# Two attentions' first loads: constants counted with their image, the row constant in two transfers, the second layer's values last

### What does this kernel compute?

```
x = x + _L0_conv_ref(_gn(x), ...)      # first layer
    scores = einsum('bnqe,bnke->bnqk', q, k_cat) * scale
    scores = where(mask_cat, scores, NEG_INF); attn = softmax(scores)
    o = einsum('bnqk,bnke->bnqe', attn, v_cat);  return o @ out_w.T + out_b
x = x + _L1_conv_ref(_gn(x), ...)      # second layer
    attn = einsum('bqd,bkd->bqk', q, k) + rel_h[..., None] + rel_w[..., None, :]
    out = einsum('bqk,bkd->bqd', softmax(attn), v);  ... out @ proj_w.T + proj_b
```

### What does the change do?

Both attentions lose `consts_in`. The constants of an image are counted on the semaphores of that image's own loads (`max_in[par]`, `main_in[par]`), whose targets grow by `MAX_CONSTS` and `MAIN_CONSTS`. The row constant is loaded in two transfers, its 96 rows and its last row, right behind `ident`, and counted on `first_in`. The main constants of image 0 stand ahead of `load_main(0, 0)`; those of image 1 are issued inside stage 0, ahead of that stage's `load_main`. In layer 0 the early `place_rows(0, 0, False)` stands ahead of `load_max(0, 1)`, and the wait for the next stage's `max_in` stands behind the first step's scores. In layer 1 the values leave `load_main`: `load_values` is issued last, has semaphores of its own, and PE waits for them ahead of a stage's first product with values. Two clearing semaphores of layer 1 become one.

```diff
-    FIRST = 16 * (3 if local else 2)
-    CONSTS = 16 * (1 + (2 * 3 + 2 if local else 2 + 1))
-    MAIN = 16 * (8 if local else 9)
+    FIRST = 16 * 3
+    MAX_CONSTS = 16 * (2 if local else 1)
+    MAIN_CONSTS = 16 * (3 if local else 1)
...
+            def main_consts(par):
+                sp.dma_start(k_a[96:128, par, 0:keys_n], dram[f"one_a{layer}"][:, 0:keys_n]).then_inc(main_in[par], 16)
+                if local:
+                    sp.dma_start(q_a[96:128, par], dram["mask_a"]).then_inc(main_in[par], 16)
+                    sp.dma_start(q_b[0:2 * SIDE, par], dram["mask_b"]).then_inc(main_in[par], 16)
...
             load_max(0, 0)
-            max_consts(0, first_in)
+            max_consts(0)
             sp.dma_start(ident[:, :], dram["ident"]).then_inc(first_in, 16)
+            sp.dma_start(k_b[0:M_ROW], dram[f"one_b{layer}"][0:M_ROW]).then_inc(first_in, 16)
+            sp.dma_start(k_b[M_ROW:B_ROWS], dram[f"one_b{layer}"][M_ROW:B_ROWS]).then_inc(first_in, 16)
+            main_consts(0)
             load_main(0, 0)
-            sp.dma_start(k_b[:, :, :], dram[f"one_b{layer}"]).then_inc(consts_in, 16)
-            for par in range(2):
...
+            place_rows(0, 0, False)
             load_max(0, 1)
-            max_consts(1, consts_in)
-            place_rows(0, 0, False)
+            max_consts(1)
...
+                if is_first(n):
+                    main_consts(1)
...
-                pe.wait_ge(main_in[b], (h + 1) * MAIN)
-                if not is_last(n):
-                    pe.wait_ge(max_in[1 - b], (h + 1 + b) * MAX)
+                pe.wait_ge(main_in[b], (h + 1) * MAIN + MAIN_CONSTS)
...
+                    if k == 0 and not is_last(n):
+                        pe.wait_ge(max_in[1 - b], (h + 1 + b) * MAX + MAX_CONSTS)
...
-            pe.wait_ge(consts_in, CONSTS)
```

In `attention_full` the same is done, and besides:

```diff
+            def load_values(h, b):
+                own = dram["values1"][b * TILES:(b + 1) * TILES, :, bass.ds(h, 1)].rearrange("t p o n -> p t (o n)")
+                sp.dma_start(v[:, b], own).then_inc(values_in[b], 16)
...
             load_main(0, 0)
+            load_values(0, 0)
...
+                    if is_first(n):
+                        max_consts(1)
+                        main_consts(1)
                     load_max(h + b, 1 - b)
                     load_main(h + b, 1 - b)
+                    load_values(h + b, 1 - b)
...
+                if p == 0:
+                    pe.wait_ge(values_in[b], 16 * (n // B + 1))
```

More of the change, by code:

```diff
@@ L786, in attention @@
     first_in = sem(f"first_in{layer}")
-    consts_in = sem(f"consts_in{layer}")
     padded = sem(f"padded{layer}")
@@ L847, in _, with max_consts @@
         def _(sp):
-            def max_consts(par, done):
-                sp.dma_start(k_m[32:128, par], dram[f"one_m{layer}"][:, 0:keys_n]).then_inc(done, 16)
+            def max_consts(par):
+                sp.dma_start(k_m[32:128, par], dram[f"one_m{layer}"][:, 0:keys_n]).then_inc(max_in[par], 16)
                 if local:
-                    sp.dma_start(q_m[32:128, par], dram["mask_m"]).then_inc(done, 16)
+                    sp.dma_start(q_m[32:128, par], dram["mask_m"]).then_inc(max_in[par], 16)
+            def main_consts(par):
[3 more added lines that the diff above has]
+                    sp.dma_start(q_b[0:2 * SIDE, par], dram["mask_b"]).then_inc(main_in[par], 16)
             def load_main(h, b):
@@ L1074, in _ @@
             pe.wait_ge(first_in, FIRST)
-            pe.wait_ge(max_in[0], MAX)
+            pe.wait_ge(max_in[0], MAX + MAX_CONSTS)
             for u in range(NA):
@@ L1564, in attention_full @@
     first_in = sem("ffirst_in")
-    zeros_ready = sem("fzeros_ready")
-    consts_in = sem("fconsts_in")
+    values_in = [sem(f"fvalues_in_{i}") for i in range(2)]
     main_in = [sem(f"fmain_in_{i}") for i in range(2)]
@@ L1578, in attention_full @@
     lead_ready = sem("flead_ready")
-    neg_clear = sem("fneg_clear")
+    cleared = sem("fcleared")
     neg_ready = sem("fneg_ready")
@@ L1587, in attention_full @@
     result_out = [sem(f"fresult_out_{i}") for i in range(2)]
-    FIRST = 16 * 2
-    CONSTS = 16 * (1 + 2 + 1)
-    MAIN = 16 * 9
+    FIRST = 16 * 3
+    MAIN = 16 * 8
+    MAX_CONSTS = 16
+    MAIN_CONSTS = 16
     MAX = 16 * 4
@@ L1684, in _ @@
             load_max(0, 0)
-            max_consts(0, first_in)
+            max_consts(0)
             sp.dma_start(ident[:, :], dram["ident"]).then_inc(first_in, 16)
+            sp.dma_start(k_b[0:M_ROW], dram["one_b1"][0:M_ROW]).then_inc(first_in, 16)
+            sp.dma_start(k_b[M_ROW:B_ROWS], dram["one_b1"][M_ROW:B_ROWS]).then_inc(first_in, 16)
+            main_consts(0)
             load_main(0, 0)
[L1688 to L1691, removed]
+            load_values(0, 0)
             def stage(h, b):
@@ L1974, in add_parts @@
                                         ALU.add).then_inc(sum_ready, 1)
-            dve.wait_ge(neg_clear, 1)
+            dve.wait_ge(cleared, 2)
             for m in range(AHEAD):
@@ L2003, in _ @@
         def _(pool):
-            nc.gpsimd.memset(neg_max[:, :, :], 0.0).then_inc(neg_clear, 1)
-            nc.gpsimd.memset(zeros[:, :], 0.0).then_inc(zeros_ready, 1)
+            nc.gpsimd.memset(neg_max[:, :, :], 0.0).then_inc(cleared, 1)
+            nc.gpsimd.memset(zeros[:, :], 0.0).then_inc(cleared, 1)
             def rivals(h, b):
-                pool.wait_ge(max_in[b], (h + 1) * MAX)
+                pool.wait_ge(max_in[b], (h + 1) * MAX + MAX_CONSTS)
                 ours = k_m[0:D, b, RIVALS]
```

15 lines of the change are left out of this document (5 added, 10 removed).

### What did one profiled run look like?

The page is one execution under the profiler, slowest core; times in us unless marked ns, Lnnn a source line. Parts: engine busy times, 40 slices in busy tenths (PEclk is TensorE's granted clock), DMA queues, the critical chain, the costliest instruction groups (busy, mean ns, idle before and its releaser), DMA issues. The chain is left out here.

```text
span 3050.5 us, 83697 instructions
## 1 busy us (share of the span) xinstructions
PE 2799.7 (92%) x33912; PEld 1865.2 (61%) x33912; DVE 2432.8 (80%) x5303; ACT 2029.2 (67%) x3870; POOL 1802.7 (59%) x1498
## 2 busy tenths in 40 slices
PE   3895999997869994999999999999999999999988
PEld 2453777775434541666666666666666666666655
DVE  6754888886666653999899999998999999999976
ACT  3332676776444441777777777777777777777776
POOL 3453555554520052777777777777777777777774
PEclk9997999998979996999999999999999999999999
DMA  3325565565717777133233222223332222222215
GB/s 150 152 106 124 143 143 139 143 142 149 255 51 209 219 189 151 28 63 58 55 66 59 55 54 54 54 54 85 85 85 54 54 55 54 54 54 54 55 41 164
DMA packets 220805, 301.96 MB, mean 99 GB/s; under 512 B 134779, under 2 KB 168661, under 8 KB 216085
## 3 DMA queue, kind: packets, MB, share of 16 engines
q1 hardware_dynamic: 218116, 289.43, 39.2%
q0 software_dynamic: 2304, 7.19, 0.7%
HBM read 196.56 MB, written 92.64 MB: 95 GB/s over the span
## 5 line engine op out<-in xcount | busy, mean ns | idle before, releaser
L1933 POOL TENSOR_TENSOR fprob_low<-fprob 128x768 f16<-128x768 f32 x864 | 1252.2, 1471 | 503.3 <-ACT fprob L1889 503.3
L1889 ACT ACTIVATE fprob<-fscores 128x768 f32<-128x768 f32 x1296 | 1048.5, 809 | 260.9 <-PE fscores L1766 220.1
L1954 DVE TENSOR_REDUCE fpart_max<-fmax_acc 128x1 f32<-128x384 f32 x1728 | 919.0, 557 | 194.5 <-PE fmax_acc L1737 155.5
L1737 PE MATMUL fmax_acc<-fk_m,fq_m 128*128 128x384 f16 x2592 | 845.4, 327 | 28.0 <-DMA fident<-in_ident 24.8
L1764 PE MATMUL fscores<-fq_a,fk_a 128*128 128x384 f16 x2592 | 841.6, 325 | 16.7 <-DMA fk_m<-in_one_m 16.7
L1766 PE MATMUL fscores<-fq_b,fk_b 97*128 97x384 f16 x2592 | 846.9, 327 | 0.0
L1791 PE MATMUL fout_acc<-fv,fprob 128*128 128x65 f16 x7776 | 610.0, 191 | 4.4 <-POOL fprob_low L1933 3.5
L1792 PE MATMUL fout_acc<-fv,fprob_low 128*128 128x33 f16 x7776 | 592.9, 178 | 0.6 <-issue 0.6
L1791 PEld LDWEIGHTS fout_acc<-fv,fprob 128*128 128x128 bf16 x7776 | 540.7, 97 | 83.4 <-POOL fprob_low L1933 5.6
L1792 PEld LDWEIGHTS fout_acc<-fv,fprob_low 128*128 128x128 f16 x7776 | 486.0, 96 | 77.0
L1933 DVE TENSOR_TENSOR fprob_low<-fprob 128x768 f16<-128x768 f32 x432 | 436.6, 1011 | 6.9 <-ACT fprob L1889 6.9
(11 more groups left out here) (145 smaller groups left out, 4318.8 us busy)
## 6 DMA issues: line engine op xcount, KB each, us to landing
q_a<-q_hi SPq DMA_DIRECT2D x48, 432.0 KB, 5.9
fq_a<-q_hi SPq DMA_DIRECT2D x48, 432.0 KB, 8.0
q_a<-q_lo SPq DMA_DIRECT2D x24, 432.0 KB, 7.6
row_bias<-bias_slot SPq DMA_DIRECT2D x48, 216.0 KB, 4.7
col_bias<-bias_slot SPq DMA_DIRECT2D x72, 144.0 KB, 5.2
fq_a<-q_lo SPq DMA_DIRECT2D x24, 432.0 KB, 8.6
fq_a<-col_bias SPq DMA_DIRECT2D x24, 432.0 KB, 16.8
fq_b<-row_bias SPq DMA_DIRECT2D x24, 432.0 KB, 5.7
```

The source lines that it names most:

```text
L1737: nc.tensor.matmul(max_acc[:, piece_bank(g, u, j), 0:PIECE], q_m[:, b, tile * 128:(tile + 1) * 128], k_m[:, b, piece * PIECE:(piece + 1) * ...
L1889: nc.scalar.activation(prob[:, (n * STEPS + k) % RING, :].rearrange("p (j n) -> p j n", j=2), scores[:, 2 * (k % 2):2 * (k % 2) + 2, 0:UNI ...
L1933: engine.tensor_tensor(prob_low[:, slot, :], prob[:, slot, :], prob[:, slot, :].bitcast(BF16)[:, 1::2], ALU.subtract).then_inc(done, 1)
L1954: nc.vector.reduce_max(part_max[:, u % 2, j // PIECES, j % PIECES:j % PIECES + 1], max_acc[:, piece_bank(g, u, j), 0:PIECE], axis=AX.X).th ...
```

### What were the times without the change?

| what | value |
|---|---|
| median of the runs | 3047.97 us (3045.14 to 3052.37) |
| the profiled execution | 3052.34 us, its span 3050.5 us |
| TensorE busy in the span | 2799.7 us (92%) |
| VectorE, ScalarE, GpSimd busy | 2432.8, 2029.2, 1802.7 us |
| attention of layer 0 | from about 241 to 740 us |
| attention of layer 1 | from about 1164 to 2970 us |

### What happened to the run time?

The edit saved 0.93% of the run time.

| | before | changed |
|---|---|---|
| median of the runs beside each other, us | 3049.03 (4 runs, 3045.14 to 3052.37) | 3020.72 (4 runs, 3018.31 to 3023.65) |
| ratio, 95% interval | | 0.9907 (0.9894 to 0.9920) |
| profiled execution and its span | 3052.34, 3050.5 | 3018.31, 3016.3 |

The change saves 28.3 us; 25.8 were forecast (3022), and the time lies in the range of 3014 to 3031. Run again twice, the changed kernel took 3023.23 and 3021.32 us beside 3055.61 and 3048.09 for the kernel before.

A forecast was written before the change was run, and what follows sets the result against it. PE was taken to bound the kernel, so idle time saved at the layers' starts is kept: 9.9 us in layer 0 plus 15.9 in layer 1, 25.8 off the median 3047.97, gives 3022 us, range 3014 to 3031.

The forecast's parts named there:

- The one engine: Both layers' starts: one DMA engine carries the whole 97-row constant, 173.8 KB, delaying later transfers; 96 rows would use sixteen.
- rival B: Both starts: the 96 rows still ride one engine, 12.8 us; gains together 9 us, time 3039; 4 in 100.
- Steps 1 to 3: Layer 0's start: first scores at 265.0, stage 1's first maximum product at 269.9, 11.8 us earlier than before.
- the tail: Layer 0's start: 2.7 us added to loads' landing beyond bytes at 217 GB/s, read from the old order's last main load.
- Step 4: Layer 0's stage 1: image 1's constants delay its main loads; start at 288.6, gain 9.9 us, bounds 7.5 to 11.8.
- the 1.7 us that I had allowed for the clock: Both layers' starts: the clock's rise after idle taken as 0, with 1.7 us either way.
- Step 5: Layer 0 from stage 1 on: old order, wait later and its loads a stage early; gain nothing.
- Step 6: Layer 1's start: row constant ahead of the maxima costs 0.8 us, unhidden; maxima end at 1192.0.
- Step 7: Layer 1's first scores follow the maxima directly at 1192.0, main data landing by 1191.5; gain 15.9 us.
- Step 8: Layer 1's values, loaded last, land between 1191.3 and 1200.3, needed at 1197.8; no stall, bound 2.5 us.
- The sum: Whole kernel: 9.9 us from layer 0 and 15.9 from layer 1, together 25.8 us; time 3022.

The follow-up runs named there:

- e1: Kernel before, with only the row constant split into 96 rows and one row, nothing moved; 3030.12 us beside 3050.69, ratio 0.9928.
- e2: Changed kernel with the row constant whole again, one transfer of 97 rows at its new place; 3040.75 us, ratio 0.9967.
- e8: Changed kernel with layer 0's wait for the next stage's maximum loads back ahead of each stage's first scores; 3035.20 us, ratio 0.9939.
- e7: Changed kernel with column bias in three transfers, row constant counted on main loads, layer 0's image 1 constants copied on chip; 3009.67 us, ratio 0.9857.
- e9: Changed kernel with layer 0's wait for the next maximum loads back ahead of the scores in stages 1 to 22 only; 3028.90 us.
- e5: Changed kernel with layer 1's column bias for the maximum products loaded in three transfers of 16 rows; 3018.03 us, ratio 0.9883.
- e4: Changed kernel with the row constant's two transfers counted on image 0's main loads semaphore, place in the queue kept; 3024.89 us, one execution.
- e3: Changed kernel with layer 1's values back among the main loads, ahead of the bias rows; 3022.83 us, ratio 0.9908.

### Why was the prediction right, and where not?

**The one engine (its first part, and rival B).** Right. Reading 22 GB/s at a share of 0.06 as the 173.8 KB of the row constant told the cause, and e1 and e2 confirm it from both sides: the split alone brings 20.6 of 28.3 us; without it the new order gains 10. The rule of the Trainium skill that the prediction cites held in both halves: with 97 rows the share fell to 0.06, with 96 rows and one it stayed at 0.85 up to 272 us (e1). With the split, the rest of the change is worth the difference of two ratios, 0.9928 and 0.9907, some 6 us. The place of the wait alone costs more than that in e8. So what else was reordered brings nothing in the whole time that these runs can show, though e8's first product with values in layer 1 comes 35.4 us behind the first issue for e1's 37.4.

**Steps 1 to 3, layer 0's first scores.** Forecast at 265.0, 250.1 for the maxima and 269.9 for the first maximum product of stage 1; measured 264.21, 250.48 and 268.73. The gain at that product, 281.69 - 268.73 = 13.0 us, is 1.2 more than the 11.8 of the sum. The first load was issued at 241.60 where I had taken 241.0, so 5.68 MB at 217 GB/s end at 267.8, and the tail was 0.9 us, not the 2.7 that I put on every landing. That tail was read from a full queue; here the traffic had a gap (a DMA share of 0.27 from 262 to 263 us), which is likely why, but no run tests it.

**Step 4, what is given back.** Forecast: stage 1 at 288.6, 9.9 us gained. Measured: 287.79; behind the first issues 57.11 - 46.18 = 10.9. Right in mechanism: the idle 2.47 us ahead of stage 1 end with the main loads, and e7, which takes image 1's constants out of the traffic, wins 6 us there. The clock's rise after the first idle time was hidden in stage 0, as forecast. But the clock fell a second time, which step 4 hadn't counted: the idle time ahead of stage 1 was followed by a low clock in it (0.51 from 287 to 294 us, for 1.00 in stage 1 before):

```profile
287.00:294.00 7.00, 6.21 (x60) 5.41 (x61) 2.07 (x8) 3.23 (x8) 1.40 (x2) 0.51 0.08 24
```

```profile
298.50:305.50 7.00, 6.91 (x104) 5.92 (x105) 5.04 (x16) 5.31 (x15) 3.47 (x6) 1.00 0.23 52
```

Stage 1 took 21.5 us for 19.7. At stage 2 the gain is 76.8 - 67.7 = 9.1 us, within the 1.7 us that I had allowed for the clock.

**Step 5, "from stage 1 on: nothing".** This step failed: it put the later stages at nothing. It looked only at whether the loads were in, but layer 0's later stages took 414.2 us on average with the wait behind the first scores and 419.1 with it ahead. e8 and e9 tie that to the place of the wait; how it acts stays open.

**Step 6, the maxima of layer 1 0.8 us later.** The term was mis-sized: 14.34 us behind the first issue for 12.84, 1.5 us, and 14.7 and 14.9 in the repeats. It also missed a second wait. I had counted only the row constant on PE's own wait. But the change counts `one_m` on `max_in`, and GpSimd waits for that ahead of the subtraction that PE waits for. GpSimd started 10.4 us behind the first issue before, released by the column bias (the line below), and 13.3 in the changed kernel, released by `one_m` (its line stands at e5):

```profile
1173.97 0.90 POOL L2012 TENSOR_TENSOR fk_m<-fk_m 32x384 f16<-32x384 f16 x1 [9.83 <-DMA fq_m<-col_bias]
```

In the changed kernel the subtraction ends at 1157.19 + 0.90 = 1158.09, 14.2 us behind the first issue; before, it ended at 11.3, ahead of `ident`. The row constant lands no sooner: ScalarE, which waits for it too, starts at 1158.07.

```profile
1158.07 0.20 ACT L1881 ACTIVATE fwarm<-fident 1x1 f32<-1x1 f16 x1 [12.89 <-DMA fk_b<-in_one_b]
```

So two waits end together, and e4, which takes only one away, wins nothing. e5 brings both forward by dealing out the column bias, which stands ahead of `one_m`, `ident` and the row constant in the queue. No run takes `one_m` off GpSimd's wait alone.

**Step 7, layer 1's scores.** Forecast 15.9 us less, measured 44.36 - 28.96 = 15.4; the 0.7 us by which step 6 was short cover the difference. That the main loads come in time even with the values among them, e3 shows.

**Step 8, no stall for values.** Right: L1801 stands without idle time at 35.2 us behind the first issue for 50.2. SyncE was held up all the same, 18.5 us on the issue behind the values for 13.70 before, with the second stage's loads behind it, which nothing waited for yet:

```profile
1152.94 18.50 SPq L1650 DMA_DIRECT2D fk_m<-in_one_m  x1
```

**The sum.** 9.1 (layer 0 to stage 2) + 15.0 (layer 1 to the first values) + about 5 (layer 0's later stages) = 29 us, for 28.3 measured and 25.8 forecast. The two main terms, 9.9 and 15.9, were right to 1 us each; their small misses, by the clock in stage 1 and the later maxima, were both losses, and the 5 us that step 5 had at nothing more than made up for them. That the total came within 3 us is in part luck. The prediction's own range is also short at its upper end: with 2 us for the median added there as at the lower end, the bounds give 3031 and not 3029, which the final range of 3014 to 3031 does hold.

### What carries over to other kernels?

When a transfer is late, look at the DMA share before the bytes: a share of one sixteenth at 22 GB/s was a transfer that one engine carried alone, and cutting off the odd row was worth more than reordering everything around it. Check every load's outer dimension in the build for such numbers (97, 3), above all those that start a phase, and whether a load that you count on another semaphore is now waited for by a further engine. Constants of a second buffer can be copied on chip by an engine that idles while the loads bound the start. And a wait that was met long ago was not free to place here: it cost 5 to 8 us in 22 stages, so try it behind the first work that doesn't need it, and measure over several runs.

### What did the runs show of the hardware that was not expected?

- One engine's share holds what comes behind it in the queue even when the other fifteen are through: before the change the share was 0.06 for 8 us at 22 GB/s, and splitting off one row (e1) took these away. In e2 the maxima behind the undivided 97 rows started 11.9 and 9.6 us later than with the split; an even sixteenth of the busy rate, 217 / 16 = 13.6 GB/s, gives 12.8 us as an estimate.
- A load whose outer dimension is 3 cost 5.4 us at a phase's start against three loads of 16 rows each (e5: 14.3 to 8.9 us).
- ScalarE copied 128 x 2304 f16 in 2.10 us and 32 x 6912 in 5.96; loading 96 x 2304 takes an estimated 442 KB / 217 GB/s = 2.0 us of all DMA engines.
- In layer 0 stages of the same work took about 18.5 us with the full clock and 19.4 to 22.0 where it fell, and one kernel's profiles differed by 4 us in 22 stages (409.7 to 413.7). A single profile can't price a change of 5 us there.
